# A selective scan cut in tiles of two states by 64 channels, with half of its drives made by TensorE

**Profile.** One profiled execution on the slowest core, in us unless ns is written; L12 is line 12 of the kernel. 1 busy time (PEld: TensorE's weight loads), 2 busy tenths in 40 slices (PEclk: granted clock), 3 DMA queues, 4 the chain that ended last, 5 costly groups with the idle time before them and its releaser, 6 DMA issues. The chain is left out here.

```text
span 3675.3 us, 72261 instructions
## 1 busy us (share of the span) xinstructions
PE 3191.6 (87%) x20682; PEld 1978.1 (54%) x20682; DVE 2633.9 (72%) x3823; ACT 1891.7 (51%) x3788; POOL 2156.6 (59%) x1311
## 2 busy tenths in 40 slices
PE   8968948888888888888888675999798975999999
PEld 4446624444454455544455464666576864555555
DVE  2457749999999999999999576444453346665665
ACT  2237756666666666666666453444343443444443
POOL 2238869999999999999999343222211122222222
PEclk9979968999999999999999885999898985999999
DMA  2224555666666656666665331011100123333332
GB/s 85 78 104 194 219 194 167 190 190 189 189 185 190 190 188 190 185 191 187 190 190 164 102 94 42 24 26 26 29 26 24 45 53 70 70 73 72 71 76 55
DMA packets 276307, 443.47 MB, mean 121 GB/s; under 512 B 124026, under 2 KB 208380, under 8 KB 268028
## 3 DMA queue, kind: packets, MB, share of 16 engines
q1 hardware_dynamic: 276220, 442.39, 40.2%
HBM read 358.46 MB, written 79.74 MB: 119 GB/s over the span
## 5 line engine op out<-in xcount | busy, mean ns | idle before, releaser
L1173 POOL TENSOR_TENSOR scan.part<-scan.state,scan.bc 128x992 f32<-128x992 f32 x512 | 1156.3, 2293 | 56.4 <-DVE scan.state L1122 29.3
L929 PE MATMUL scan.y_ps<-scan.part,keep.ident 128*128 128x496 f32 x2048 | 984.1, 620 | 67.1 <-POOL scan.part L1173 66.7
L1025 ACT ACTIVATE scan.decay_ps<-scan.ins,scan.a_neg 128x494 f32<-128x494 f32 x768 | 513.1, 673 | 451.1 <-DVE scan.state L1122 451.0
L929 PEld LDWEIGHTS scan.y_ps<-scan.part,keep.ident 128*128 128x128 f32 x2048 | 386.6, 202 | 552.7 <-issue 343.5
L1122 DVE TENSOR_TENSOR_SCAN scan.state<-scan.decay_ps,scan.drive 128x496 f32<-128x496 f32 x576 | 645.7, 1165 | 9.0 <-ACT scan.decay_ps L1025 9.0
L2608 POOL TENSOR_TENSOR moe2.accT<-moe2.accT,moe2.wy 128x256 f32<-128x256 f32 x217 | 157.6, 726 | 441.4 <-DVE moe2.wy L2575 441.4
L2532 ACT ACTIVATE moe2.hid<-moe2.hid_ps,moe2.b 128x256 f32<-128x256 f32 x496 | 208.3, 471 | 341.2 <-PE moe2.hid_ps L2481 341.2
L2564 DVE TENSOR_SCALAR moe2.hid<-moe2.hid_ps,moe2.b 128x256 f32<-128x256 f32 x496 | 217.2, 479 | 189.7 <-PE moe2.hid_ps L2481 189.7
L1100 DVE TENSOR_TENSOR scan.drive<-scan.dtu_ps,scan.bc 128x992 f32<-128x992 f32 x288 | 335.2, 1164 | 7.7 <-ACT scan.dtu_ps L1010 7.6
L974 PEld LDWEIGHTS scan.shared_ps<-scan.diag,scan.dtuT 124*128 124x128 f32 x2048 | 250.5, 193 | 80.6 <-issue 79.0
L2481 PE MATMUL moe2.hid_ps<-moe2.now,moe2.w 64*128 64x256 f32 x1984 | 283.8, 405 | 5.5 <-ACT moe2.now L2545 5.5
(11 more groups left out here) (288 smaller groups left out, 5091.2 us busy)
## 6 DMA issues: line engine op xcount, KB each, us to landing
scan.bc<-rates SPq DMA_DIRECT2D x384, 496.0 KB, 4.3
scan.ins<-spill SPq DMA_DIRECT2D x32, 1488.0 KB, 7.8
spill<-min.kept SPq DMA_DIRECT2D x32, 992.0 KB
scan.bc<-rates SPq DMA_DIRECT2D x128, 248.0 KB, 3.7
moe2.gates<-spread SPq DMA_DIRECT2D x62, 512.0 KB, 6.2
spill<-min.steps SPq DMA_DIRECT2D x32, 496.0 KB, 2.6
tok.xt<-xT SPq DMA_DIRECT2D x16, 512.0 KB, 4.4
min.x<-turned.normT SPq DMA_DIRECT2D x32, 124.0 KB, 2.1
```

The source lines that it names most:

```text
L929: last = pe.matmul(y_ps[:, k, 0:PAIR], ident[:, :], part[n % DEPTH][:, k, :], start=False, stop=(n == STATES - 1), skip_group_check=True)
L1025: act.activation((kept_decay if n in PE_DRIVES else decay)[k][:, :, 1:L], dt[:, :, 1:L], ACT.Exp, scale=a_neg[:, k, n:n + 1]).then_inc(dec ...
L1173: pool.tensor_tensor(part[n % DEPTH][:, :, :], state[n % DEPTH][:, :, :], over_tiles(bc[n % RING][:, 1, :], KH), ALU.mult).then_inc(parted, 1)
```

**Starting point.**

| what | value |
|---|---|
| profiled execution | 3677.11 us |
| its span in the trace | 3675.3 us |
| TensorE, VectorE, GpSimd, ScalarE busy over the span | 87%, 72%, 59%, 51% |
| first and last gate of the scan (L1128), 32 of them | at 598.0 and 2033.3 us |
| from 1000 to 1200 us: VectorE, GpSimd, TensorE, ScalarE busy | 196.09, 193.34, 176.87, 125.31 us |
| sums of the scan, 128 output rows, 496 columns (L929) | 984.1 us busy in 2048 products |
| outputs of the last mixture, 64 output rows in two column tiles, 256 columns (L2492) | 270.6 us busy in 1984 products |
| norm ahead of the first experts, 31 chunks (L115) | first xn at 2198.4, last at 2250.5 us |
| norm ahead of the second experts, 31 chunks (L115) | first xn at 3013.9, last at 3066.2 us |

**Reference program.**

```python
def step(h, inp):
    dt_t, B_t, C_t, u_t = inp
    dA = jnp.exp(dt_t[..., None] * A)
    h = dA * h + (dt_t * u_t)[..., None] * B_t[:, None, :]
    y = jnp.einsum('bds,bs->bd', h, C_t)
    return (h, y)
...
y = jnp.swapaxes(ys, 0, 1) + D_param * u
y = y * _silu(z)
return jnp.einsum('ble,de->bld', y, out_proj_w)
```

**Change tried.** Tiles of the scan hold two states by 64 channels, 16 "places" a pair, each of two tiles of 496 columns. One load of B and C serves two places, and is asked for as two DMAs of 64 partitions. Steps, and steps times input, are loaded or copied into tiles that hold 64 channels twice. TensorE sums with a folded identity into 64 output rows, and makes the drives of all 8 odd places, for which ScalarE lays 32 diagonals a pair instead of 16; VectorE makes 6 drives and GpSimd 2. Columns of B for the pair after are loaded as eight states at a time behind the gate, and laid from place 5 on. In the norms ahead of the experts ScalarE takes the root, VectorE the reciprocal, and GpSimd scales.

```diff
...
-    RING = 8
-    POOL_DRIVES = (5, 9, 13)
-    PE_DRIVES = (7, 10, 12, 15)
     BLOCKS = PAIR // HALF
+    PLACES = STATES
     LEAD = 4
     EARLY = 3
-    DVE_DRIVES = [n for n in range(STATES) if n not in POOL_DRIVES + PE_DRIVES]
+    ORDER = [m // 2 + (m % 2) * (STATES // 4) for m in range(STATES // 2)]
+    POOL_DRIVES = (6, 14)
+    PE_DRIVES = tuple(range(1, PLACES, 2))
+    DVE_DRIVES = [p for p in range(PLACES) if p not in POOL_DRIVES + PE_DRIVES]
     NDVE, NPOOL, NPE = len(DVE_DRIVES), len(POOL_DRIVES), len(PE_DRIVES)
-    LAST = DVE_DRIVES[-1]
-    BEHIND = {1: 7, 4: 10, 6: 12, 8: 15}
-    LAID_BEHIND = {0: 0, 1: 1, 7: 2, 10: 3}
+    COUPLES = NPE // 2
+    LAYS = 2 * BLOCKS
+    LAG = 5
+    FIRST_PE = STATES // 2
+    def couple(p):
+        return (p // 4) * 2 + p % 2
+    def half_of(p):
+        return p % 4 // 2
...
+        twice_dt, twice_dtu = ([sc.sb(f"{n}{s}", [P, KH, 2, PAIR]) for s in slots] for n in ("twice_dt", "twice_dtu"))
+        bc = [sc.sb(f"bc{o}", [P, 2, PAIR]) for o in range(len(ORDER))]
...
+        drive_ps = sc.ctx.enter_context(nc.psum_tensor("scan.drive_ps", [P, 2, 512], F32))
+        b_ps, aux_ps = sc.bank("b_ps"), sc.bank("aux_ps")
+        dtuT = [sc.sb(f"dtuT{s}", [P, KH, BLOCKS, P]) for s in slots]
+        bT = [sc.sb(f"bT{s}", [P, BLOCKS, STATES - FIRST_PE]) for s in slots]
+        diag = [sc.sb(f"diag{w}", [P, 2, BLOCKS, HALF]) for w in range(COUPLES)]
...
                 def load(t, s):
+                    n = number(t, s)
                     sp.dma_start(ins[s][:, :, :, :].rearrange("p x k c -> p (x k c)"),
-                                 spill[bass.ds(number(t, s), 1)].rearrange("a p x k c -> (a p) (x k c)")
-                                 ).then_inc(ins_in[s], 16)
+                                 spill[bass.ds(n, 1)].rearrange("a p x k c -> (a p) (x k c)")).then_inc(ins_in[s], 16)
+                    for i in range(2):
+                        for j in quarters:
+                            sp.dma_start(twice_dt[s][lanes[i], :, j, :],
+                                         spill[bass.ds(n, 1), lanes[j], DT, :, :].rearrange("a p k c -> (a p) k c")
+                                         ).then_inc(twice_dt_in[s], 16)
                 def load_columns(t, s):
-                    for j, n in enumerate(PE_DRIVES):
-                        move_rows(sp, bT[s][:, j, :],
-                                  rates[bass.ds(number(t, s), 1), n, 0, :].rearrange("a (q t) -> t (a q)", t=HALF),
-                                  bT_in[s], allow_slow_non_contiguous=True)
-                def load_rates(t, s, n):
-                    if n in PE_DRIVES:
-                        sp.dma_start(bc[n % RING][:, 1, :],
-                                     rates[bass.ds(number(t, s), 1), n, 1, :].broadcast_to([P, PAIR])
-                                     ).then_inc(bc_in[n % RING], 16)
-                        return
-                    sp.dma_start(bc[n % RING][:, :, :].rearrange("p x c -> p (x c)"),
-                                 rates[bass.ds(number(t, s), 1), n:n + 1].rearrange("a n x c -> (a n) (x c)")
-                                 .broadcast_to([P, 2 * PAIR])).then_inc(bc_in[n % RING], 16)
-                def refill(t, s, n):
-                    sp.wait_ge(parted, number(t, s) * STATES + n + 1)
+                    for q in range(BLOCKS):
+                        move_rows(sp, bT[s][:, q, :],
+                                  rates[bass.ds(number(t, s), 1), FIRST_PE:, 0, q * HALF:(q + 1) * HALF]
+                                  .rearrange("a n t -> t (a n)"), bT_in[s], allow_slow_non_contiguous=True)
...
+                def spread_dtu(t, s):
+                    sp.wait_ge(dtu_ready, number(t, s) + 1)
                     sp.sem_inc(asked, 1)
-                    if n + RING < STATES:
-                        load_rates(t, s, n + RING)
-                    elif not is_job(t, s, PAIRS - 1):
-                        load_rates(*job_after(t, s), n + RING - STATES)
+                    for i in range(2):
+                        for j in quarters:
+                            sp.dma_start(twice_dtu[s][lanes[i], :, j, :], dtu[s][lanes[j], :, :]
+                                         ).then_inc(twice_dtu_in[s], 16)
...
+                def refill(t, s, o):
+                    sp.wait_ge(parted, counted(t, s, o // 2 * 4 + 2 + o % 2) + 1)
+                    sp.sem_inc(asked, 1)
+                    load_rates(*job_after(t, s), o)
...
-                    for n in range(EARLY + 2):
-                        refill(t, s, n)
+                    final = is_job(t, s, PAIRS - 1)
                     if not is_job(t, s, 0):
                         sp.wait_ge(gated_ready, number(t, s))
                         sp.sem_inc(asked, 1)
-                        if not is_job(t, s, PAIRS - 1):
+                        if not final:
                             load(*job_after(t, s))
                             load_columns(*job_after(t, s))
                         store(*job_before(t, s))
-                    for n in range(EARLY + 2, STATES):
-                        refill(t, s, n)
+                    if not final:
+                        for o in range(len(ORDER)):
+                            if o == len(ORDER) // 2:
+                                spread_dtu(*job_after(t, s))
+                            refill(t, s, o)
...
+                def add_up(t, s, p):
+                    pe.wait_ge(parted, counted(t, s, p) + 1)
+                    pe.sem_inc(seen, 1)
+                    for j in quarters:
+                        last = pe.matmul(y_ps[lanes[j], half_of(p), 0:PAIR], fold[:, :], part[p % DEPTH][:, j, :],
+                                         start=False, stop=(p in (PLACES - 3, PLACES - 1)), skip_group_check=True)
                     last.then_inc(summed, 1)
...
+                def make_drive(t, s, p):
+                    x = PE_DRIVES.index(p)
+                    w, k = x // 2, x % 2
+                    pe.wait_ge(laid, (number(t, s) * COUPLES + w + 1) * LAYS)
+                    if x == 0:
+                        pe.wait_ge(turned_kept, (number(t, s) + 1) * KH)
+                    for j in quarters:
+                        pe.wait_ge(scanned, scans(counted(t, s, p) - 2, j))
+                        pe.sem_inc(seen, 1)
+                        for q in range(BLOCKS):
+                            for i in range(2):
+                                last = pe.matmul(drive_ps[lanes[i], j, q * HALF:(q + 1) * HALF],
+                                                 dtuT[s][0:HALF, k, q, lanes[j]], diag[w][0:HALF, i, q, :], start=True,
+                                                 stop=True, skip_group_check=True)
+                        last.then_inc(pe_driven, 1)
...
+                    make_drive(t, s, LAG)
                     pe.wait_ge(y_ready, (number(t, s) + 1) * KH)
-                    for n in range(STATES):
-                        add_up(t, s, n)
-                        if n in BEHIND:
-                            make_drive(t, s, BEHIND[n])
-                    if not is_job(t, s, PAIRS - 1):
-                        for k in halves:
-                            turn(*job_after(t, s), k)
+                    for p in range(PLACES):
+                        if p and p + LAG in PE_DRIVES:
+                            make_drive(t, s, p + LAG)
+                        if p == PLACES - 3 and not final:
+                            make_drive(*job_after(t, s), 1)
+                        add_up(t, s, p)
+                        if p in (9, 11) and not final:
+                            turn(*job_after(t, s), (p - 9) // 2)
+                    if not final:
+                        make_drive(*job_after(t, s), 3)
...
+                def keep_b(t, s, m):
+                    act.wait_ge(bc_in[2 * m], (number(t, s) + 1) * 32)
+                    before = sum(p < 4 * m for p in DVE_DRIVES)
+                    if m or not is_job(t, s, 0):
+                        act.wait_ge(driven, number(t, s) * NDVE + before)
+                    act.activation(b_ps[:, 0:PAIR], bc[2 * m][:, 0, :], ACT.Copy).then_inc(b_kept, 1)
+                def feed(t, s, p):
+                    n = 2 * ORDER[couple(p)]
+                    for j in quarters:
+                        dt = twice_dt[s][:, half_of(p), j, :].rearrange("p (b t) -> p b t", b=2)
+                        q = 2 * half_of(p) + j
+                        act.wait_ge(scanned, scans(counted(t, s, p) - 2, j))
+                        act.activation((kept_decay if p in PE_DRIVES else decay)[j][:, :, 1:L], dt[:, :, 1:L], ACT.Exp,
+                                       scale=a_neg[:, q, n:n + 1]).then_inc(decay_ready, 1)
...
+                def lay(t, s, w, at):
+                    act.wait_ge(bT_in[s], (t + 1) * MOVED * BLOCKS)
                     if not is_job(t, s, 0):
-                        act.wait_ge(driven, number(t, s) * NDVE)
```

(226 more changed lines are left out.)

131 lines of the change are left out of this document (51 added, 80 removed).

**After the run.** Change in run time: +8.3%.

The changed kernel takes 3978.02 us (median; 3974.78 to 3982.2) against 3672.45 us before, measured beside it: ratio 1.0833, 95% interval 1.0814 to 1.0851. Its profiled execution has a span of 3972.4 us, 297.1 us more than the 3675.3 us before.

A forecast was written before the change was run, and what follows sets the result against it. VectorE was taken to set the 46.3 us pair, GpSimd as full; a new wait for columns of B made it 55 us. Sum: 3671 + 267 - 6 + 5 - 15, about 3920 us, range 3730 to 4010.

The forecast's parts named there:

- Slower, and by how much: Whole kernel: slower, chance 0.79, at about 3920 us; faster 0.19, within 0.2% 0.02.
- one new wait of 12.9 us a pair: Scan, place 6: late columns of B put its scan at 20.5 us after the gate, where VectorE would arrive after 7.6.
- The engines' own work: Scan: by work alone VectorE falls from 45.5 to about 42.3 us a pair, GpSimd from 45.0 to 42.8.
- My allowance for friction: Scan: without a new wait, pairs were expected to take 43.5 to 44 us.
- the way to the other side: Scan: columns land within 7 us of the gate, the wait vanishes, 2.5 us a pair gained, 3576 us; faster, chance 0.19.
- the way from place 6 to the next gate's end: Scan: VectorE has 13 places, 5 drives and the gate left there, 34.9 us, making 55 us a pair.
- The columns of B hold ScalarE at place 5: Scan: ScalarE lays the next pair's columns from place 5, ahead of place 6's decays, so late columns delay that scan.
- The columns come 18.5 us after the gate: SyncE queue: doubled elements take about 14 us, behind input and step loads (2.5 us), plus 2 us for landing.
- TensorE in column tiles pays for its extra drives: Scan: TensorE's sums in two column tiles cost about half per product, which pays for the extra drives.
- The small terms: Outside the pairs' wait: first and last pairs gain 6 us, scan start costs some 5, norm stages give back perhaps 15.

**Why the prediction was right.**

The main cause of the 8% is that ScalarE, which works its list in order, met two waits for data of the next pair, and the decays of the present pair stood behind them. One was for columns of B, which its lays from place 5 on need, and the other for the turned input, which it copies at places 12 and 14. They kept VectorE waiting for decays for 256.2 and 157.0 us, 13.3 us a pair in all. With the columns asked for a pair earlier and the turn moved ahead of TensorE's drives, and nothing else of the work changed, both waits were gone and the kernel took 3560.0 us, 3% less than the kernel before, against 3978.0 with them.

- **Slower, and by how much.** Forecast were 3920 us in a range of 3730 to 4010, and 55 us a pair; measured were 3978.0 and 56.0. That closeness is partly luck. The forecast had one new wait of 12.9 us a pair; there were two, 8.3 and 5.1 us over the 31 intervals, 13.3 together. One term too large and one missing nearly cancelled.
- **The engines' own work, 42.3 us a pair for VectorE and 42.8 for GpSimd.** Held. With both waits gone the pairs were 42.6 us apart and GpSimd was busy for 1320.1 of 1321.4 us. My allowance for friction, 43.5 to 44 us without a new wait, was too large by about 1 us a pair, and with it the 3576 us given for the way to the other side, where 3560.0 were measured with both waits away. (The 34.9 us given for the way from place 6 to the next gate's end add up to 34.7 from their own terms; the 55 us a pair stay.)
- **The columns of B hold ScalarE at place 5.** Held. Asked for one pair earlier, they let the kernel take 3735.2 us, and VectorE's wait for the decays of even places, 256.2 us, was gone.
- **The columns come 18.5 us after the gate, since twice the elements take twice the time to ask for (14 us).** This step missed. They came after 14.6 us: the five requests ahead took 3.8 (2.5 were forecast), asking for the columns 8.7, landing 1.9 (2 were forecast). Nor do the elements set the time of asking: with the columns asked for ahead of the input and the steps, the same eight requests took 4.1 us, the columns came after 6.3 us, and the kernel took 3743.6 us. So what stood ahead of them, 2.5 MB in five requests, made them 8.2 us later, and their own requests, 4.1 us, are the smaller part. Whether it is the bytes or the count of the transfers ahead that holds the queue, no run separates. The term was 12.9 us a pair in my sum and 8.5 in the trace, in each of the 30 pairs that have it. The Trainium skill, "DMA: Bandwidth & Descriptors", section "Queues, rings and completion order", says that descriptors of one issuing engine are consumed in ring order on each DMA engine; these two orders of the same loads, 14.6 against 6.3 us, agree with that.
- **A wait that the forecast did not see.** ScalarE copies the turned input of the next pair at places 12 and 14. TensorE turned it only behind the drive of place 13 (the second time 15), which itself waits for the scan of place 11 (13), and behind two sums. ScalarE waited 267.1 us for that, and 157.0 us of it reached VectorE, 5.1 us a pair. With the turn moved ahead of those drives alone the kernel took 3827.8 us, 150.2 less.
- **TensorE in column tiles pays for its extra drives.** Held. The sums fell from 984.1 to 521.9 us busy for the same 2048 matmul records; the drives went from 254.3 us for 2048 records to 631.5 for 8192, 77 ns busy for each instead of 124. In the stretch between the gates TensorE's busy time fell from 1270.5 to 1167.1 us, at a lower mean clock. The Trainium skill, "TensorEngine Tiling (Array Packing)", section "Key Properties", says that different tiles can load and multiply in parallel; the halved sums agree.
- **The small terms.** The two norm stages ahead of the experts were 9.7 and 10.7 us shorter, 20 together, where 15 were forecast. The start cost 19 us up to the first gate and not 5: VectorE idled 30.9 us before its first drive, until the DMA had copied steps times input into the tiles that hold 64 channels twice.

**What to carry to other kernels.**

When each engine works one list in order, ask of every operation for the next round what stands behind it: a lay or a copy whose data come late delays everything after it, even what is ready. Work out, in time from the event that allows the request, when the data land and when the list gets there; if there is no slack, ask one round earlier, or move the operation that feeds it ahead of those that wait. Small loads that are needed first should be asked for first: here the order of two lines was worth 234 us of 3978.

**What the runs showed that I had not expected.**

- Asking for 3968 single elements took 8.71 us behind 2.5 MB and 4.14 us with nothing ahead. The 4.6 us between them are one request of the eight, the fourth in the pair shown; its seven neighbours took 0.32 to 0.54 us, and with nothing ahead all eight took 0.32 to 0.39:

```profile
1020.03 4.59 SPq L200 DMA_DIRECT2D scan.bT<-rates  x1
```

In the kernel before, requests with half as many elements took 0.32 to 1.62 us, behind 1.5 MB. So the length of a request in the queue's record tells of the load on the queue as well as of the request, and can't be scaled by its elements.
- With the waits TensorE's clock was lower. In the changed kernel it idled 9.48 us before the drive that began at 1034.50; the granted clock from 1030 to 1035 us was 0.54 (1 is the upper level of 2.4 GHz, 0.5 the lower of 1.2), and that drive took 3.25 us, where the next full one with the clock at 1.00 took 2.15. A drive behind shorter waits, at 1016.41, took 3.25 us too, with 0.68 granted from 1015 to 1020. Over the scan the mean was 0.94 before, 0.86 changed, 0.90 with the columns asked for earlier, 0.87 with the turn moved, and 0.99 with both waits away, though TensorE was busy for a smaller share there (79%) than before (89%). What it cost the kernel was small as far as the profile shows: VectorE waited 4.2 us for TensorE's drives in the whole scan, and where ScalarE waited 5.51 us for the turned input, up to 1049.85, the granted clock was 1.00.
- Two engines coupled through four buffers can both be full: VectorE at 98.7% and GpSimd at 99.9% of the stretch, with 11.6 us of waits in 31 pairs.
